# A vision tower on one core: weight transfers in pieces, the passage to the experts, and wider rows in the tail

## The diff under test

Stage one: the raw weights of experts 0 and 1 are loaded in eight pieces, at steps 20 to 24 and no longer at step 3, and the second attention's value projection goes ahead of the first's `values` in TensorE's order. Passage: TensorE's first tile waits for one low part alone; GpSimd's low part waits for that of VectorE; SyncE reads the first two row numbers ahead of its waits. Tail: a partition holds two neighbouring token rows (2 KB in one piece) in the reads, the residual and the output; the ring has five batches in place of three, and each batch has a semaphore of its own.

```diff
-YRING = 3
+YRING = 5
...
+PIECES = 4
+PIECE = EXPERT_COLS // PIECES
+WEIGHT_PIECES = {}
+for i, at in enumerate((0, 1, 2, 2, 3, 3, 4, 4)):
+    WEIGHT_PIECES.setdefault(LOOP_END + at, []).append((i // PIECES, i % PIECES))
...
-                if step == 3:
+                if step == LOOP_END:
                     pool.wait_ge(AB[0]["v"], 3)
                     pool.wait_ge(AB[1]["v"], 1)
                     pool.wait_ge(AB[0]["y"], 2)
                     pool.wait_ge(pat_low, len(to_split))
-                    for e in range(RAW):
-                        pool.dma_start(raw[e][:], expert_w[:, e]).then_inc(expert_loaded[e], 16)
+                for e, piece in WEIGHT_PIECES.get(step, ()):
+                    col = slice(piece * PIECE, (piece + 1) * PIECE)
+                    pool.dma_start(raw[e][:, col], expert_w[:, e, col]).then_inc(expert_loaded[e], 16)
...
+                if live(step, 2):
+                    project_v(1, Lb[2], s - 1, early)
                 if live(step, 1):
                     if past(s):
                         pe.wait_ge(AB[0]["z"], s)
                     values(0, Y, s)
-                if live(step, 2):
-                    project_v(1, Lb[2], s - 1, early)
...
                 sp.wait_ge(rows_ready, 1)
+                first_rows = [sp.value_load(row_tab[0:1, j:j + 1], min_val=0, max_val=XS_ROWS - TILE) for j in range(2)]
                 sp.wait_ge(zeroed, 16 * EXPERTS // 2)
...
                 def load(j, par, at):
-                    row = sp.value_load(row_tab[0:1, row_of(j, at)], min_val=0, max_val=XS_ROWS - TILE)
+                    if at is not None and at < 2:
+                        row = first_rows[at]
+                    else:
+                        row = sp.value_load(row_tab[0:1, row_of(j, at)], min_val=0, max_val=XS_ROWS - TILE)
...
-                    sp.dma_start(out[b * 2 * TILE:(b + 1) * 2 * TILE, :].rearrange("(g r) d -> r g d", r=TILE),
+                    sp.dma_start(out[b * 2 * TILE:(b + 1) * 2 * TILE, :].rearrange("(r g) d -> r g d", r=TILE),
...
                 pool.wait_ge(high_part, 1)
+                pool.wait_ge(experts_ready, 1)
                 P.tensor_tensor(low_[:, FIRST_COLS:EXPERT_COLS], raw[0][:, FIRST_COLS:], high[:, FIRST_COLS:EXPERT_COLS],
                                 ALU.subtract).then_inc(experts_ready, 1)
...
-                pool.dma_start(sums, residual[0:TOKENS, :].rearrange("(g r) d -> r g d", r=TILE)).then_inc(base_loaded, 16)
+                pool.dma_start(sums.rearrange("p (b g) d -> p b g d", g=2),
+                               residual[0:TOKENS, :].rearrange("(b r g) d -> r b g d", r=TILE, g=2)).then_inc(base_loaded, 16)
...
-                        pool.dma_start(yrow[:, b % YRING, k], yk[r0:r0 + 2 * TILE, :].rearrange("(g r) d -> r g d", r=TILE))\
-                            .then_inc(y_in[b % YRING], 16)
+                        pool.dma_start(yrow[:, b % YRING, k], yk[r0:r0 + 2 * TILE, :].rearrange("(r g) d -> r g d", r=TILE))\
+                            .then_inc(rows_in[b], 16)
...
-                    need = pe.value_load(need_tab[0:1, row_of(j, at_)], min_val=2, max_val=EXPERTS + 1)
-                    pe.wait_ge(experts_ready, need)
+                    if at_ == 0:
+                        pe.wait_ge(experts_ready, 1)
+                    else:
+                        need = pe.value_load(need_tab[0:1, row_of(j, at_)], min_val=2, max_val=EXPERTS + 1)
+                        pe.wait_ge(experts_ready, need)
```

More of the change, by code:

```diff
@@ L57 @@
 LOOP_END = GROUPS - 2
+PIECES = 4
[3 more added lines that the diff above has]
+    WEIGHT_PIECES.setdefault(LOOP_END + at, []).append((i // PIECES, i % PIECES))
+assert PIECE * PIECES == EXPERT_COLS
 def program(nc, patches, tok_w, tok_b, pos, a_wqk, a_wv, a_wo, b_wqk, b_wv, b_wo, ln1, ln2, router,
@@ L140, in program @@
         dw_loaded = [sem(f"dw_loaded{i}") for i in range(2)]
-        y_in = [sem(f"y_in{i}") for i in range(YRING)]
+        y_in = [sem(f"y_in{i}") for i in range(3)]
         spare_zeroed, base_loaded, rows_ready = (sem(n) for n in ("spare_zeroed", "base_loaded", "rows_ready"))
@@ L970, in program @@
         assert BATCHES * 2 == OUT_TILES
+        rows_in = y_in + y_placed + y_fetched[0:2]
+        rows_in_first = [0] * 3 + [16 * ((TILES - 1 - i) // 4 + 1) for i in range(4)] + [16 * ((TILES - 1 - i) // 4 + (i < (TILES - 1) % 4)) for i in range(2)]
         yrow = raw[1][:, 0:YRING * 4 * DIM].rearrange("p (i k g d) -> p i k g d", i=YRING, k=2, d=DIM)
@@ L1052, in split @@
                     h, l = (x[:, e % RING * EXPERT_COLS:(e % RING + 1) * EXPERT_COLS] for x in (high, low_))
-                    pool.wait_ge(expert_loaded[e % RAW], 16 * (e // RAW + 1))
+                    pool.wait_ge(expert_loaded[e % RAW], 16 * (e // RAW + PIECES))
                     if e >= RING:
@@ L1122, in _ @@
                 attention_act(act)
-                act.wait_ge(expert_loaded[0], 16)
+                act.wait_ge(expert_loaded[0], 16 * PIECES)
                 A.activation(high[:, 0:FIRST_COLS], raw[0][:, 0:FIRST_COLS], ACT.Copy).then_inc(first_high, 1)
@@ L1357, in _ @@
                         base(b)
-                    pe.wait_ge(y_in[b % YRING], 32 * (b // YRING + 1))
+                    pe.wait_ge(rows_in[b], rows_in_first[b] + 32)
                     for k in range(2):
```

## The program it belongs to

```python
# x: 64 images of 3x96x96; 36 patches each, width 256; 2304 tokens
h = patches(x) @ W.T + b + pos
h = layernorm(h + attn_windowed(h))                # 16 heads of 16
x = h + causal_attn(rmsnorm(h, ln1_w))             # 16 heads, 8 kv heads, rope
h2 = rmsnorm(x, ln2_w)
topv, topi = top_k(softmax(h2 @ router_w), 2)      # 8 experts, 2 for each token
weights = one_hot(topi) @ (topv / topv.sum())
gate, up = h2 @ w_gate[e], h2 @ w_up[e]            # 256 -> 896
moe = sum over e of (silu(gate) * up * weights[e]) @ w_down[e]
out = layernorm(h + (x + moe))                     # float32 throughout
```

## Baseline

| what | before |
|---|---|
| median of 3 runs | 921.56 us (919.68 to 923.61) |
| the profiled execution, its own time | 921.3 us |
| its span in the trace | 919.5 us |
| mean granted TensorE clock | 0.962 of full speed |
| PE busy | 833.7 us (91%) |
| POOL busy | 535.9 us (58%) |
| DVE busy | 526.0 us (57%) |
| ACT busy | 352.6 us (38%) |
| chain that ended last | PE 72%, issue 8%, POOL 7%, SPq 5%, DMA 4% |

### Profiler output for the unedited kernel

The page is one execution under the profiler, slowest core; times in us unless marked ns, Lnnn a source line. Parts: engine busy times, 40 slices in busy tenths (PEclk is TensorE's granted clock), DMA queues, the critical chain, the costliest instruction groups (busy, mean ns, idle before and its releaser), DMA issues.

```text
span 919.5 us, 20633 instructions
## 1 busy us (share of the span) xinstructions
PE 833.7 (91%) x6131; PEld 752.0 (82%) x6132; DVE 526.0 (57%) x1435; ACT 352.6 (38%) x942; POOL 535.9 (58%) x504
## 2 busy tenths in 40 slices
PE   5778799999999999999873699999999999999975
PEld 4567699999999999999763599999999999999931
DVE  1455476677776777767854454555555455545426
ACT  1434355656556565665544121112111211121115
POOL 2444366656666657666553997462845568782252
PEclk9999799999999999999975799999999999999999
DMA  6213422222222222212112444414141145442136
GB/s 207 55 37 136 184 66 74 71 68 65 66 78 64 72 65 66 79 45 69 54 49 85 155 156 148 148 34 154 28 149 34 33 147 154 145 148 66 56 113 214
DMA packets 61941, 88.22 MB, mean 96 GB/s; under 512 B 19381, under 2 KB 51690, under 8 KB 60884
## 3 DMA queue, kind: packets, MB, share of 16 engines
q1 hardware_dynamic: 49056, 41.26, 15.9%
q0 software_dynamic: 10352, 45.02, 14.2%
q10 hardware_dynamic: 2500, 1.52, 0.6%
HBM read 51.27 MB, written 22.80 MB: 81 GB/s over the span
## 4 chain that ended last, share of the span: by engine, by line
PE 72%; issue 8%; POOL 7%; SPq 5%; DMA 4%; DVE 2%; ACT 1%; ACTq 0%; POOLq 0%; DVEq 0%
PE L L781 6%; SPq L294 5%; PE X L1279 5%; PE X L1280 4%; PE X L1281 4%; PE L L1281 4%; PE L L1280 4%; PE L L1279 4%; PE L L1303 4%; PE Y L806 3%; PE Y L1280 3%; PE Y L1279 3%; PE Y L1281 3%; PE X L806 3%; PE L L758 3%
## 5 line engine op out<-in xcount | busy, mean ns | idle before, releaser
L1209 DVE CAST act_high<-L 128x512 fp32r<-128x512 f32 x86 | 53.7, 624 | 168.2 <-PE L L1303 168.2
L1056 POOL TENSOR_TENSOR w_high<-raw,nil 128x5376 fp32r<-128x5376 f32 x7 | 64.0, 9147 | 77.8 <-PE L L1281 77.8
L357 POOL TENSOR_TENSOR ot_low<-work,ot_high 128x216 fp32r<-128x216 f32 x44 | 24.9, 566 | 128.5 <-ACT ot_high L486 128.5
L1279 PE MATMUL L<-w_high,act_high 128*128 x301 | 92.0, 306 | 0.0
L346 POOL TENSOR_TENSOR work<-work 108x768 f32<-108x768 f32 x44 | 69.2, 1573 | 36.3 <-DMA work<-work 36.2
L1281 PE MATMUL L<-w_high,act_low 128*128 x301 | 85.3, 283 | 0.0
L1280 PE MATMUL L<-w_low,act_high 128*128 x301 | 85.1, 283 | 0.0
L781 PE MATMUL L<-work 128*128 128x108 f32 x616 | 80.2, 283 | 4.3 <-ACT xt_high L456 3.0
L1058 POOL TENSOR_TENSOR w_low<-raw,w_high 128x5376 fp32r<-128x5376 f32 x7 | 82.7, 11819 | 0.5
L781 PEld LDWEIGHTS L<-work 128*128 128x128 f32 x616 | 74.5, 197 | 8.3 <-ACT xt_high L456 6.0
L1130 ACT ACTIVATE sg<-Y 128x384 f32<-128x384 f32 x43 | 21.1, 491 | 148.4 <-PE Y L1281 148.4
(11 more groups left out here) (229 smaller groups left out, 2385.2 us busy)
## 6 DMA issues: line engine op xcount, KB each, us to landing
raw<-in_expert_w POOLq DMA_DIRECT2D x8, 2688.0 KB, 9.2
work<-work SPq DMA_DIRECT2D x396, 36.0 KB
work<-in_patches SPq DMA_DIRECT2D x22, 324.0 KB, 3.1
xa<-expert_rows_in SPq DMA_DIRECT2D x43, 128.0 KB, 2.1
yt<-expert_rows_out POOLq DMA_DIRECT2D x42, 128.0 KB, 2.4
raw<-token_rows_out POOLq DMA_DIRECT2D x18, 256.0 KB, 4.4
expert_rows_out<-rr SPq DMA_DIRECT2D x22, 128.0 KB
expert_rows_out<-hc SPq DMA_DIRECT2D x21, 128.0 KB, 1.7
```

Of the source, the lines that this page charges most:

```text
L1056: P.tensor_tensor(h, raw[e % RAW][:], nil[:].to_broadcast([128, EXPERT_COLS]), ALU.add).then_inc(high_part, 1)
L1209: V.tensor_copy(high, src).then_inc(high_done, 1)
L1279: T.matmul(ps, x[0], w_high, start=start, stop=False)
```

## A guess before measuring

Four places with different limits, the loop bound by TensorE: step 3 10.5, passage 1.5, tail 8.5 and order 2 us gained, less 3 us for the pieces, make 19.5 us, so 902 us, range 892 to 911 us.

## On the chip

Change in run time: -0.97%.

| what | before | after |
|---|---|---|
| median of 4 runs | 921.54 us (919.68 to 923.61) | 912.86 us (910.83 to 914.03) |
| ratio to before | | 0.9903 (95% interval 0.9875 to 0.9931) |
| span of the profiled execution | 919.5 us | 911.0 us |
| mean granted clock | 0.962 | 0.956 |

A forecast was written before the change was run, and what follows sets the result against it.

The forecast's parts named there:

- the way in which the change could have ended slower: Loop swap costs 1 us in each of some 20 steps, drain steps stretch: about 925 us; chance of slower 0.02.
- The other half of it: Drain: the pieces stretch every step by 4 us, part of the slower ending at about 925 us.
- Step 3: Stage one: without the weight loads, 8.8 us of long value spread and about 2 us of lowered clock go: minus 10.5 us.
- The pieces in the drain: Drain: eight pieces carry the same bytes and take GpSimd's issue time; only some land beside a spread: plus 3 us.
- The order of the value projection: TensorE's quarter-microsecond wait before the first attention's values gets filled, over some twenty steps: minus 2 us.
- The tail: Eighteen read issues need 13 us; ring of five and 2 KB pieces move the end by nearly that: minus 8.5 us.
- The passage: First tile stops waiting for GpSimd's low part, 1 us; row numbers read early, another half: minus 1.5 us.
- the row numbers read early: Passage: reading them early gives another half microsecond, within the minus 1.5 us.

## Review

### Why the prediction was right in its direction and 11 us too far

**The main cause.** The loads of the experts' weights cost nearly as much in their new place as in the old one. They had been at step 3 of stage one and went, in eight pieces, to the drain, its last steps up to the first high part of expert 0's weights. Leaving step 3 gave 10.5 us. The drain got 10.0 us longer, of which the pieces account for 6.0 to 7.5 us and the rest goes with the new order of TensorE's products. With the whole loads back at step 3 the kernel took 917.6 us, 0.991 of the kernel before as run beside it, against 0.990 for the full change. Of the 13.9 us that step 3 and the loop gave, stage one kept 1.0 us. What the full change gained beyond that is the tail (5.7 us) and the passage with stage two (1.8 us).

**The sum.** The forecast was 19.5 us, the profiles moved by 8.5 us. Against the forecast the drain was 7.0 us worse, the first steps 2.9 us and the tail 2.8 us; the loop was 1.4 us better and the passage with stage two 0.3 us. The direction was right, but these are misses in three terms, not one. Of the way in which the change could have ended slower, the loss of 1 us in each loop step didn't occur: a steady one fell from 19.33 to 19.18 us. The other half of it, drain steps stretched by 4 us each, came in part: steps 20, 21 and 22 grew by 2.4, 2.5 and 3.9 us.

**Step 3, forecast 10.5 us: met.** The step fell from 30.4 us to 19.9 us. The forecast put 8.8 us down to the long spread of the values and 2 us to a lowered clock, which makes 10.8 us and was rounded to 10.5 us. The granted clock from 97 to 110 us rose from 0.70 to 1.00; what that alone is worth wasn't measured. With the whole loads at step 3 added to the changed kernel the ratio rose by 0.9%, 8.4 us.

**The pieces in the drain, forecast 3 us: this step failed, the largest term that was mis-sized.** The mechanism had been named, bytes beside the spreads, but their price was twice as high. The drain took 93.8 us in place of 83.7 us. With the whole loads back at step 3 and no pieces it took 86.2 us, so the pieces cost 7.5 us there; with TensorE's old order and the pieces it took 89.7 us, so they cost 6.0 us. That it is the bytes was tried: the eight issues with 4 KB each cost nothing that shows (85.8 us for the drain, 914.3 us in all), and the same issues with full bytes took 92.4 us and 923.3 us. The forecast assumed that only some pieces land beside a spread. In the changed kernel's profile most do: GpSimd's wait for the spread behind a piece is 3.4 to 3.8 us in three of four steps, before 0.7 to 2.3 us. It isn't so every time; in another trace with the same stage one the four waits are 3.6 us, none, 2.4 us and 1.4 us. The last transfer of a spread lasts 4.2 to 5.4 us beside a piece, and 2.0 to 3.6 us where there are no such bytes.

In the first step of the drain the last transfer of the spread, issued by SyncE, took 2.03 us before and 4.21 us with a piece that GpSimd had issued. The Trainium skill ("DMA: Bandwidth & Descriptors", "Rules for kernel authors") says that spreading DMAs over SyncE, ScalarE and GpSimd doesn't help the bandwidth, as they all run on the same 16 DMA engines and interleave. The traces agree with it by these two numbers.

**The order of the value projection, forecast 2 us faster: this step failed too.** The second attention's value projection was put ahead of the first's products with the values, to fill a wait of a quarter of a microsecond. The loop did gain, 0.15 us in a steady step and 3.4 us from step 4 to step 20. Twenty such waits make some 5 us, and the forecast took 2 us, as part might return elsewhere. But it priced nothing at the loop's two ends, and there as much or more came back. Step 2 to 3 took 19.8 us in every kernel with the new order there (five of five), and 17.3 to 18.2 us in the three with the old one, and the drain took 2.0 to 2.5 us more even without pieces. Taken together that is no gain. With the old order everywhere the kernel took 911.6 us, ratio 0.9855 against 0.9903 for the full change; by the ratios the new order costs 4 us, but the intervals overlap, so a loss isn't shown for certain. With the new order kept in the loop alone it took 909.2 us, ratio 0.9851: 2.1 us ahead at step 20 by the traces, and 0.6 us behind at the end of stage one. The loop is bound by TensorE (busy 39.1 of 40 us from 97 to 137 us in the changed kernel); the drain's chain runs mostly through issues and transfers (from 405 to 505 us, 26% issue, 21% SyncE's queue and 14% transfers of the spread). Why the drain gives the gain back is open. The granted clock from 464 to 484 us was 0.50 with the new order in the loop alone and 0.70 with the old order; but it was also 0.50 and 0.80 in two traces with the new order everywhere, so it doesn't settle the matter.

**The tail, forecast 8.5 us: measured 5.7 us.** It was sized by GpSimd's issues of the reads, 0.72 us each. Those took even less (0.54 us), but the ring of five still held GpSimd up (2.25 us in one wait for TensorE), and counted from the last scatter the issues ended 7.1 us sooner. Behind them another 1.4 us were lost: a batch of two tiles costs VectorE 1.95 us, seen as an unbroken chain from the second batch to the last, and that had not been set against the issues. In the old profile VectorE waited for TensorE between batches (2.8 us in three waits on the later banks), which hid it. With VectorE's Newton step on the inverse root (four small operations a batch) left out, the tail fell by 1.1 us only, as TensorE's four products, 1.72 us a batch, took over. Which part the 2 KB pieces have in the 5.7 us, and which the ring of five, wasn't tried.

**The passage, forecast 1.5 us: measured 1.2 us to the first product, 1.8 us with stage two.** TensorE's first tile no longer waits for GpSimd's low part, and the split of its rows became the last wait, as forecast. Counted from the first high part, the split ended 0.4 us sooner, against the half a microsecond forecast for the row numbers read early; that edit wasn't tried alone.

### What to carry to other kernels

A bulk transfer moved out of one stage has to be priced where it lands: look up which small transfers are on the chain there, and if both are issued in the same part of a step, reckon that most of them collide and take about twice as long, as they did here. A reordering that pays in the steady loop of a pipeline has to be checked in its first and last steps, where other waits rule, before its gain is multiplied by the number of steps. When the engine that sets the pace of a short chain is relieved, write down the time per batch of each engine behind it; the next one (here VectorE at 1.95 us, then TensorE at 1.72 us) gives the real gain.

### What the runs showed of the hardware that was not expected

GpSimd's low part of 128x1792 took 7.04 us when it started 0.67 us behind the start of VectorE's own of 128x3584, and 3.98 us when it started behind its end; VectorE's took 3.89 us both times. Of the 7.04 us, 3.22 us lay beside VectorE's operation and 3.82 us behind it, nearly the whole 3.98 us. So while VectorE worked, GpSimd's operation got next to nothing done (an estimate from these rows). Letting GpSimd wait for VectorE therefore delayed its end little: counted from VectorE's start, it began at 4.1 us and not at 0.7 us, and ended at 8.0 us and not at 7.7 us.

The read issues of the tail on GpSimd fell from 0.72 us to 0.54 us each when a piece grew from 1 KB to 2 KB, at the same 256 KB an issue. The ring and its semaphores changed in the same kernel, and the two weren't tried apart.
